# Fetching x ahead of the attention weights and moving the gate-row matmuls behind the transposes of x in a one-core transformer layer

## What was changed

The load of x is issued before that of the attention weights. The eight gate-row matmuls become a function, and TensorE executes them in the first batch after the 16 transposes of x and before the query product. VectorE's wait for GpSimd's last constants moves from before the first batch to the end of its gate arithmetic, ahead of the first mask. VectorE's order of work (weight copy, then statistics of x) and ScalarE's own wait for the constants stay.

```diff
         def _(sp):
             sp.dma_start(cond_sb, cond[:, :]).then_inc(cond_in, 16)
+            sp.dma_start(xb[:, :, :], x[0, :, :].rearrange("(t p) d -> p t d", p=P)).then_inc(x_in, 16)
             sp.dma_start(attn_sb[:, :, :], attn_w.rearrange("(c p) n -> p c n", p=P)).then_inc(attn_in, 16)
-            sp.dma_start(xb[:, :, :], x[0, :, :].rearrange("(t p) d -> p t d", p=P)).then_inc(x_in, 16)
             sp.dma_start(wmod_sb, w_mod.rearrange("(c p) n -> p c n", p=P)).then_inc(wmod_in, 16)
...
                 dve.tensor_tensor(ga_gb, size, sign, ALU.mult).then_inc(setup_dve, 1)
                 dve.wait_ge(setup_dve, 4)
-
-            dve.wait_ge(consts_made, 2)
+                dve.wait_ge(consts_made, 2)
...
             mm.then_inc(setup_pe, 1)
-            for half in range(2):
-                for c in range(DC):
-                    o = 2 * D + half * 512
-                    mm = pe.matmul(tp[half][0:B, :], silu_c[:, c, :],
-                                   wmod_sb[:, c, o:o + 512], start=(c == 0), stop=(c == DC - 1))
-            mm.then_inc(setup_pe, 1)
             pe.wait_ge(router_in, 16)
+
+            def gate_rows():
+
+                for half in range(2):
+                    for c in range(DC):
+                        o = 2 * D + half * 512
+                        mm = pe.matmul(tp[half][0:B, :], silu_c[:, c, :],
+                                       wmod_sb[:, c, o:o + 512], start=(c == 0), stop=(c == DC - 1))
+                mm.then_inc(setup_pe, 1)
...
                             if t == (half + 1) * NT // 2 - 1:
                                 mm.then_inc(sc_full[c], 1)
-                if not first:
+                if first:
+                    gate_rows()
+                else:
                     values(b - 1, NT - 1)
```

## What the kernel has to compute

```python
mod = (silu(c) @ wmod).reshape(4, 6, 1, 256)          # c 4x256, wmod 256x1536
sa, ca, ga, sb, cb, gb = (mod[:, n] for n in range(6))
ga = (2 * (ga >= 0) - 1) * maximum(abs(ga), 0.25)     # gb likewise
h = layernorm(x) * (1 + ca) + sa                      # x 4x1024x256
q, k, v = split(h @ W, 3)                             # W 256x768
s = triu(q @ k.T / 16); s = where(s == 0, -9e15, s)
x = x + ga * (softmax(s) @ v)
h = layernorm(x) * (1 + cb) + sb
x = x + gb * moe(h)        # router, top 2 of 8 experts, silu(h@gate) * (h@up) @ down
```

## Baseline

| quantity | value |
|---|---|
| median of 3 executions | 832.4 us (832.34 to 833.91) |
| span of the profiled execution | 833.7 us |
| TensorE matmul busy | 678.4 us (81%) |
| TensorE weight load busy | 501.5 us (60%) |
| GpSimd busy | 368.6 us (44%) |
| VectorE busy | 346.8 us (42%) |
| ScalarE busy | 221.7 us (27%) |

### Profiler output for the unedited kernel

How to read it: one execution, slowest core, us unless ns; L and a number is a source line. 1 busy time by engine, 2 the same in 40 slices (tenths; PEclk the granted TensorE clock), 3 DMA queues, 4 the chain that set the end, 5 groups by cost and what they waited for, 6 DMA issues and landing times.

```text
span 833.7 us, 12147 instructions
## 1 busy us (share of the span) xinstructions
PE 678.4 (81%) x3112; PEld 501.5 (60%) x3113; DVE 346.8 (42%) x956; ACT 221.7 (27%) x478; POOL 368.6 (44%) x501
## 2 busy tenths in 40 slices
PE   6899999989999772899998787888888888787700
PEld 4476666666656451678776666666666676666500
DVE  2575378449626976443332222222232222232100
ACT  2146344534625445122212111111111111111100
POOL 3013313842670488756444444444444444444440
PEclk9999999999999985799999999999999999999955
DMA  4349801321220122354333333333333333333226
GB/s 164 132 134 352 292 13 46 118 79 38 82 83 26 39 78 76 96 129 83 64 62 60 59 59 57 57 59 64 61 62 57 57 58 65 60 63 57 44 38 208
DMA packets 51553, 71.48 MB, mean 86 GB/s; under 512 B 6428, under 2 KB 42276, under 8 KB 51336
## 3 DMA queue, kind: packets, MB, share of 16 engines
q0 software_dynamic: 16704, 27.11, 18.0%
q1 hardware_dynamic: 34824, 44.07, 16.8%
HBM read 47.83 MB, written 27.52 MB: 90 GB/s over the span
## 4 chain that ended last, share of the span: by engine, by line
DMA 33%; issue 26%; POOL 21%; PE 14%; DVE 2%; POOLq 1%; ACT 1%; SPq 0%; DVEq 0%
DMA sum_hbm<-y_sb,place_i 31%; POOL gb_rows L569 7%; POOL rows_hbm L486 5%; PE sc L1270 3%; PE po L1285 2%; POOL h L507 2%; PE sc L1343 2%; POOL h L508 1%; POOL place_i L564 1%; PE sc L1451 1%; PE tp L1298 1%; POOL rstd L499 1%; PE tp L1239 1%; POOL low L514 1%; DMA rows_hbm<-h_rows,slot_i 1%
## 5 line engine op out<-in xcount | busy, mean ns | idle before, releaser
L1451 PE MATMUL sc<-high,hinT 128*128 x568 | 201.5, 416 | 62.2 <-DVE hinT L1160 58.7
L1451 PEld LDWEIGHTS sc<-high,hinT 128*128 128x128 f32 x568 | 109.5, 193 | 112.1 <-issue 88.4
L774 ACT ACTIVATE act_sb<-sc 128x512 f32<-128x512 f32 x71 | 42.4, 598 | 365.6 <-PE sc L1451 365.6
L580 POOL DMA_INDIRECT sum_hbm<-y_sb,place_i x71 | 113.2, 1594 | 30.2 <-issue 21.5
L1451 PE MATMUL sc<-low,hinT 128*128 x284 | 114.5, 403 | 0.0
L569 POOL DMA_INDIRECT gb_rows<-gb_hbm,place_i x71 | 71.4, 1006 | 60.5 <-POOL place_i L564 55.3
L563 POOL COPY row_weight<-hin 128x1 f32<-128x1 f32 x71 | 13.3, 188 | 161.7 <-DMA sum_hbm<-y_sb,place_i 161.6
L499 POOL TENSOR_TENSOR rstd<-veps,minus_half 128x1 f32<-128x1 f32 x32 | 17.7, 552 | 136.5 <-DVE veps L912 133.3
L1176 DVE SCALAR_TENSOR_TENSOR y_sb<-po,row_weight,gb_rows 128x256 f32<-128x256 f32 x36 | 17.4, 484 | 141.4 <-DMA gb_rows<-gb_hbm,place_i 139.0
L486 POOL DMA_INDIRECT rows_hbm<-h_rows,slot_i x64 | 65.8, 1027 | 18.7 <-issue 16.4
L1176 DVE SCALAR_TENSOR_TENSOR y_sb<-pmisc,row_weight,gb_rows 128x256 f32<-128x256 f32 x35 | 16.9, 484 | 136.8 <-DMA gb_rows<-gb_hbm,place_i 135.1
(11 more groups left out here) (191 smaller groups left out, 972.6 us busy)
## 6 DMA issues: line engine op xcount, KB each, us to landing
hin<-rows_hbm SPq DMA_DIRECT2D x71, 129.5 KB, 2.1
work<-in_L_attn_x_dram SPq DMA_DIRECT2D x4, 1024.0 KB, 8.0
xr<-in_L_attn_x_dram SPq DMA_DIRECT2D x32, 128.0 KB, 2.5
sum_hbm<-x_h2T SPq DMA_DIRECT2D x32, 128.0 KB, 1.7
raw<-n_kernel_gating_EDF_dram SPq DMA_DIRECT2D x8, 512.0 KB, 4.8
raw<-L_ffn_kernel_up_EDF_dram SPq DMA_DIRECT2D x8, 512.0 KB, 5.8
down_sb<-ffn_kernel_down_EFD_dram SPq DMA_DIRECT2D x8, 512.0 KB, 7.1
work<-in_L_wmod_dram SPq DMA_DIRECT2D x1, 1536.0 KB, 10.3
```

Source lines behind the costliest of these rows:

```text
L580: pool.indirect_dma_start(out=sum_hbm[:, :], out_offset=bass.IndirectOffsetOnAxis(ap=place_i[:, n, 0:1], axis=0), in_=y_sb[:, n, :], in_of ...
L774: act.activation(act_sb[:, par, :], sc[0][:, par * F:(par + 1) * F], ACT.Silu).then_inc(act_made, 1)
L1451: mm = pe.matmul(sc[w][:, par * F:(par + 1) * F], hinT[:, par, x_low, c * P:(c + 1) * P], rhs, start=(c == 0 and not x_low and not w_low), ...
```

## On the chip

| | median | executions |
|---|---|---|
| before | 833.4 us | 14 (832.21 to 835.4) |
| after | 836.86 us | 14 (834.41 to 838.78) |

What follows compares the result with a forecast made beforehand. Setup was taken to hang on the attention weights' landing and TensorE's in-order work behind them. The terms 2.75 - 0.9 + 0.3 gave 2.15 us later; the forecast was 834.4 us, range 832.7 to 835.8.

Steps and rivals of the forecast that it cites:

- an early x releases nothing: VectorE at the start of setup: it takes x's statistics only behind the copy of the transposed weights; no gain.
- nothing behind setup absorbs the delay: Behind setup: the first batch follows in the same chain, so the 2.15 us sum is passed on.
- 2.75 us for the late weights: Load queue: 1024 KB of x ahead at about 380 GB/s, so the weights land near 8.35 instead of 5.60 us.
- 0.9 for TensorE's pause before the query product: TensorE before the query product: gate rows cover VectorE's scaling of transposed x, gaining about 0.9 of 1.86 us.
- 0.3 for the value weights: Value product: gate arithmetic starts about 0.3 us later, value weights were already last awaited, so 0.3 us returns as wait.
- the constants wait costs nothing: VectorE's moved wait for the constants: it lay inside an idle stretch, so moving it counts zero.
- The clock: TensorE in setup: the clock's rise was taken to come as long after the weights as before; named as the uncertainty.
- The case named as the strongest against the forecast: Setup: clock rises at its old instant near 22 us, moved gate rows run at 0.43, delay 0.7 us, 833.1.

## Afterwards

### Why the prediction had the direction right and the time wrong

**The main cause.** The kernel took 836.86 us instead of 833.4 because 1024 KB of x stand ahead of the attention weights in the one load queue. The weights land at 8.70 us instead of 5.60, and TensorE, which works in order and begins setup with them, starts 3.1 us later. With that load order alone the kernel took 1.0034 of the time before (1.0021 to 1.0048), as much as with all three parts of the change; with only the gate rows and the constants wait moved it took 0.9997 (0.9984 to 1.0009); with half of x ahead, 1.0015 (1.0006 to 1.0025).

The Trainium skill, "DMA: Bandwidth & Descriptors", section "Queues, rings and completion order", says that each DMA engine consumes the descriptors of a queue in ring order. The trace agrees: the weights landed 4.35 us after their issue as the first large load and 6.97 us after it as the second.

**Right: an early x releases nothing, and nothing behind setup absorbs the delay.** The prediction said that VectorE takes the statistics of x only behind the copy of the transposed weights. That is so (they began at 11.90 us), but it isn't what binds: with the statistics taken first they began at 6.80, and the kernel still took 1.0036 of the time before. It also said that the first batch follows in the same chain; in all eight profiles that batch took 51.7 to 51.8 us from its value product to the second batch's query product, however late it began.

**The step that failed: the sizes in the sum, and of these the delay is shown.** The prediction added 2.75 us for the late weights, took off 0.9 for TensorE's pause before the query product, and gave back 0.3 for the value weights: 2.15. The delay, 1024 KB at 380 GB/s, measured 3.1 us in the whole change and 3.3 with the load order alone, so it was 0.35 to 0.6 us too small. Part of that can be read from the GB/s slices: by the time the weights landed the queue had moved about 1.04 MB before and 2.17 MB after (estimates, with the last slice taken in part). That is 1.13 MB more, while x holds 1.05 MB, so bytes of the load behind were moving before the last of the weights had landed.

**Not shown: the gain of 0.9 us for the moved gate rows.** It was taken off in full, 0.6 us net of what comes back as a wait. In the traces the pause did go, and still no gain shows in the time: the moved rows alone measured -0.25 us (0.9997 of 830.73), anywhere from -1.3 to +0.75, and with x ahead in both the kernel took 833.68 us with the rows moved and 833.21 without. The interval holds the forecast -0.6 as well as nothing, so the times don't refute the gain. The sum with the measured delay is 2.45 us with the gain (3.1 - 0.9 + 0.25) and 3.35 without it (3.1 + 0.25), and both lie inside the measured 2.1 to 3.7.

What the runs do show is that the pause has no fixed size. It stood at 1.0 us in the profile that the prediction read, and at 2.2 us in a second execution of the same kernel, where the clock had risen before the gate rows. There the query product began at 22.59 us, earlier than the 23.11 with the gate rows moved and the old load order, and TensorE's wait ahead of it was for VectorE, which GpSimd's constants held up. One execution gave the price for all.

**Only half right: the constants wait costs nothing.** In the profile before it lay in an idle stretch. In a second execution of the kernel before it was on the chain that ended last, with VectorE held until 20.6 us. Moving it didn't show in the time either, with the gate rows moved in the same run.

**The clock.** The prediction took the clock to rise as long after the weights land as before. It doesn't: with the weights at 5.6 us in both, one execution of the kernel before ran its gate rows at 0.80 us each, the other at 0.45. So the rise came before 14.89 us in one, where the gate rows began, and close to their end at 22.48 in the other, about 7 us apart or more. The Trainium skill, "TensorE: Matmul & The Clock Gate", Part 1, says that the instant of the rise depends on where in a free-running window the first matmul falls, and varies by some 500 ns either way from run to run; these two profiles agree that it varies, but by far more than that. The case named as the strongest against the forecast did occur in the profiled execution of after: all gate rows at the higher level, value product only 0.5 us late. Over 14 executions the kernel was 0.34% slower all the same.

**The base.** The forecast of 834.4 us stood on a median of 832.4 from 3 executions; 14 gave 833.4. That is 1.0 us of the 2.46 by which 836.86 lies above the forecast, and the rest is the size: 2.0 us forecast above the base (the sum of 2.15 would have given 834.55), 3.46 between the medians. Of that 1.46 the delay accounts for 0.35 to 0.6; whether the rest is the gain that doesn't show or the spread of executions isn't known.

**Open.** Whether the moved gate rows bring anything. From TensorE's first transposes of the weights to the second batch's query product, the four profiles with the gate rows in their old place took 82.9 to 84.4 us, and the four with the rows moved 81.9 to 83.0, about 1.2 us less on average. That is one execution each, and the two ranges overlap. Behind that landmark the rest of the span took 739.7 to 743.6 us with no order by kernel, a spread of 3.9 us in which a gain of this size is lost to sight.

### What to carry to other kernels

Load first what the first engine in the chain waits for; a load put ahead of it costs its bytes at the queue's rate, and what it brings is worth nothing if its reader isn't the last to be waited for. A pause seen in one profile is not a gain of the same size in every execution: where the profile shows matmuls of one shape at two durations, take a second execution before subtracting it, and widen the range until then. When the effect is near the spread of one kernel's executions, compare medians of many, not two spans; for a change at the start, a landmark soon behind it in several traces leaves out the spread that arises later.

### What the runs showed of the hardware that was not expected

The clock can also fall within setup. In a second execution of the kernel before, TensorE was idle for 2.2 us behind VectorE, and the clock fell to the lower of its levels about a microsecond into the query product, which had begun at 22.59 us. The stretches view of that execution (us, busy time of PE, PEld, DVE, ACT and POOL, PEclk as a share of full speed, DMA share, GB/s), then one stretch of the first:

```profile
20.00:22.00 2.00, 0.39 (x4) 0.15 (x2) 1.25 (x3) 1.03 (x2) 0.41 (x2) 1.00 0.00 0
22.00:24.00 2.00, 1.41 (x3) 0.70 (x4) 1.93 (x4) 0.41 (x1) 0.00 (x0) 0.91 0.00 0
24.00:26.00 2.00, 2.00 (x4) 0.72 (x3) 1.86 (x5) 0.00 (x0) 0.00 (x0) 0.50 0.00 0
26.00:28.00 2.00, 2.00 (x5) 0.99 (x4) 1.21 (x3) 0.01 (x1) 0.00 (x0) 0.74 0.00 0
```

```profile
18.00:20.00 2.00, 2.00 (x3) 0.26 (x2) 0.00 (x0) 0.48 (x1) 1.46 (x9) 1.00 0.00 0
```

At 0.50 of full speed, 1.2 GHz, four matmuls start in two microseconds, and the query product took 8.80 us instead of 7.10. With the load order alone a pause of 2.7 us stood before the query product, and it took 8.80 us again; behind the pause of 1.0 us in the first execution it took 7.10. So, as far as these profiles go, a longer pause there cost TensorE once more behind it. A pause is not the only way down: with the gate rows moved and the old load order the clock read 0.62 and 0.53 in the two stretches from 16 to 20 us, while the transposes of x waited for ScalarE in short steps, and the query product then took 7.13 us.

The last row is a warning: the first execution ran its gate rows at 0.80 us each there, and the granted clock still reads 1.00. Ahead of the first change that these profiles record, only the durations of equal matmuls tell the level.
